# The orders of all four engines in the steady slots and in the first nine slots, and the keys' epsilon as a column of the tile of squares

### What is the reference?

```python
def xattn(h, ctx, Wq, Wk, Wv, Wo, gq, gk):       # h: layernorm of x; 8 batches of 128 rows, 16 heads of 128
    q = rmsnorm((h @ Wq).reshape(B, Sq, H, D), gq)     # x * rsqrt(mean(x*x) + 1e-5) * g
    k = rmsnorm((ctx @ Wk).reshape(B, Skv, H, D), gk)
    v = (ctx @ Wv).reshape(B, Skv, H, D)
    attn = softmax(einsum('bqhd,bkhd->bhqk', q, k) / sqrt(D))
    return einsum('bhqk,bkhd->bqhd', attn, v).reshape(B, Sq, H * D) @ Wo
...
x = x + xattn(layernorm(x), ctx_1024, Wq, Wk, Wv, Wo, gq, gk)
x = x + ffn(layernorm(x), ...)    # gelu(x @ Wg) * (x @ Wu) @ Wd, weights in 4-bit codes with scales
```

### Which lines change?

The lists of all four engines and of the loads are put in another order, in the slots written out by hand (nine instead of seven) and in the loop. The keys' scaling changes as well: ScalarE's squares carry the factor 1/D, a column of the tile of squares holds epsilon and is summed with them, so that `key_means` and the tile `kms` go away; GpSimd takes the power of the sum. The constant factor that was in the epsilon and the root moves into the two halves of the keys. The last turn of the first layernorm (part 6), which stood in the loop, is written out by hand; `ln2_variance` is cut in two; the signs, magnitudes and joins of the codes stay as they were, at other places. The lists of the first slots, reordered in the same way for all four engines, are shown for the loads, for ScalarE's and for VectorE's beginning only.

```diff
-        k_sq = sb("k_sq", [P, HG, T], F32)
+        k_sq = sb("k_sq", [P, HG, T + 1], F32)
...
-        kms = sb("kms", [P, 4, HG], F32)
...
-        LAST = NS + 4
-        LEAD = 7
+        LAST = NS + 7
+        LEAD = 9
...
+        def chunk_at(s):
+
+            return {7: 0, 19: 1, 30: 2}.get(s)
 
...
                      wo_v[:, 8 * i:8 * i + 8, :])
 
             load_wk(0)
+            load_wk(1)
             load_ct(0, 2)
-            load_wk(1)
             load_wk(2)
+            load_wk(3)
             load_wq(0)
-            load_wk(3)
             load_wq(1)
             load_wo(0)
             load_wv()
+            load_cx(0, 2)
             load_wq(2)
             load_x()
-            load_cx(0, 2)
-            load_cx(2, B)
             load_wq(3)
             load_ct(2, B)
             load_wo(1)
+            load_cx(2, B)
 
             for g in range(NG):
                 sp.wait_ge(lo_done[f"wk{g}"], 1)
...
+            nc.gpsimd.memset(k_sq[:, :, T:T + 1], EPS).then_inc(eps_set, 1)
...
             def key_root(t):
-                pool.wait_ge(k_meansq, t + 1)
-                nc.gpsimd.tensor_tensor(k_rstd[:, t % 4, :], kms[:, t % 4, :], mhalf[:, 0:HG],
+                pool.wait_ge(k_summed, t + 1)
+                nc.gpsimd.tensor_tensor(k_rstd[:, t % 4, :], kss[:, t % 4, :], mhalf[:, 0:HG],
                                         ALU.pow).then_inc(k_rstd_done, 1)
...
             for s in range(LEAD, LAST):
-                if valid(s - 1):
-                    normalise_weights(s - 1)
-                if valid(s + 1):
-                    square_low(s + 1)
-                if valid(s + 3):
-                    key_root(s + 3)
                 if batch_end(s - 6):
-                    ln2_root((s - 6) // NG)
                     ln2_norm_tile((s - 6) // NG)
-                if valid(s + 1):
-                    query_root(s + 1)
-                piece = slot_weights(s)
+                piece = slot_weights(s + 1)
                 if piece:
                     c, n, part_n = piece
                     weights(c, n, P * part_n, P * part_n + P)
+                if valid(s + 1):
+                    query_root(s + 1)
+                if valid(s):
+                    normalise_weights(s)
+                if valid(s + 2):
+                    square_low(s + 2)
+                if batch_end(s - 5):
+                    ln2_root((s - 5) // NG)
+                if valid(s + 4):
+                    key_root(s + 4)
             ln2_root(B - 1)
...
                 need(act, scores, t - NK + 1)
-                nc.scalar.activation(k_ring[:, t % NK, 0, :], T_BANK[:, :], ACT.Copy, scale=S_K).then_inc(kt_hi, 1)
+                nc.scalar.activation(k_ring[:, t % NK, 0, :], T_BANK[:, :], ACT.Copy,
+                                     scale=S_K / (S_W * S_C)).then_inc(kt_hi, 1)
 
             def square_keys(t):
                 act.wait_ge(k_proj, t + 1)
                 need(act, k_summed, t)
-                nc.scalar.activation(k_sq[:, :, :].rearrange("p h d -> p (h d)"), k_bank(t)[:, :],
-                                     ACT.Square, scale=1.0 / (S_W * S_C)).then_inc(k_squared, 1)
...
-            split("ct_a")
             split("wk0")
             split("wk1")
+            split("ct_a")
             split("wk2")
+            split("wk3")
             square_keys(0)
             split("wq0")
+            ln_high(0)
             square_keys(1)
-            split("wk3")
-            ln_high(0)
+            split("wq1")
             square_keys(2)
-            split("wq1")
+            queries_high(0)
+            square_queries(0)
             keys_high(0)
             square_keys(3)
...
             for s in range(LEAD, LAST):
-                if valid(s - 1):
-                    exponentials(s - 1)
-                if valid(s + 1):
-                    queries_high(s + 1)
-                if valid(s - 2):
-                    weights_high(s - 2)
-                if valid(s + 1):
-                    square_queries(s + 1)
+                if valid(s + 2):
+                    keys_high(s + 2)
                 if valid(s - 3):
                     mix_high(s - 3)
-                if valid(s + 3):
-                    square_keys(s + 3)
-                if valid(s + 2):
-                    keys_high(s + 2)
-                if ln_slot(s):
-                    ln_high(ln_slot(s))
                 if batch_end(s - 7):
                     ln2_high((s - 7) // NG)
-                for c in range(3):
-                    if slot_part(s) == (c, 0):
-                        scales_high(c)
-                if s == NS:
-                    gelu(0)
-                if s == NS + 1:
-                    hidden_high(0)
-                    gelu(1)
-                if s == NS + 2:
-                    hidden_high(1)
+                if valid(s):
+                    exponentials(s)
+                if s in (NS + 1, NS + 2):
+                    hidden_high(s - NS - 1)
+                if s in (NS, NS + 1):
+                    gelu(s - NS)
+                if valid(s - 1):
+                    weights_high(s - 1)
+                if valid(s + 2):
+                    queries_high(s + 2)
+                if valid(s + 2):
+                    square_queries(s + 2)
...
 
             def sum_keys(t):
                 dve.wait_ge(k_squared, t + 1)
+                if t == 0:
+                    dve.wait_ge(eps_set, 1)
                 nc.vector.reduce_sum(kss[:, t % 4, :], k_sq[:, :, :], AX_X).then_inc(k_summed, 1)
-
-            def key_means(t):
-                dve.wait_ge(k_summed, t + 1)
-                nc.vector.tensor_scalar(kms[:, t % 4, :], kss[:, t % 4, :], 1.0 / (D * k_c2), EPS / k_c2,
-                                        ALU.mult, ALU.add).then_inc(k_meansq, 1)
 
             def keys_low(t):
                 dve.wait_ge(kt_hi, t + 1)
-                nc.vector.scalar_tensor_tensor(out=k_ring[:, t % NK, 1, :], in0=T_BANK[:, :], scalar=S_K,
+                nc.vector.scalar_tensor_tensor(out=k_ring[:, t % NK, 1, :], in0=T_BANK[:, :],
+                                               scalar=S_K / (S_W * S_C),
...
                 nc.vector.bn_aggr(ln2_small[:, 0:2], ln2_raw[:, :]).then_inc(ln2_mean, 1)
+
+            def ln2_variance(b):
                 dve.wait_ge(ln2_mean, b + 1)
                 nc.vector.tensor_scalar(ln2_small[:, 2:3], ln2_small[:, 1:2], EPS, None,
                                         ALU.add).then_inc(ln2_var, 1)
@@ -848,41 +874,44 @@
                                                in1=xt_hi[:, :, cols], op0=ALU.mult,
...
             split("wk0")
             ln_norm_tile(0)
+            split("ct_a")
             split("wk1")
             split("wk2")
             gain()
+            ln_norm_tile(1)
             sum_keys(0)
-            ln_norm_tile(1)
-            key_means(0)
             split("wq0")
+            ln_low(0)
             sum_keys(1)
             normalise_keys(0)
-            key_means(1)
-            ln_low(0)
+            split("wq1")
             sum_keys(2)
-            split("wq1")
+            normalise_keys(1)
...
+            ln2_variance(0)
             for s in range(LEAD, LAST):
-                if batch_end(s - 5):
-                    add_attention((s - 5) // NG)
-                if valid(s + 2):
-                    normalise_keys(s + 2)
-                if valid(s - 2):
-                    weights_low(s - 2)
-                if valid(s):
-                    row_tops(s)
-                if valid(s + 1):
-                    queries_low(s + 1)
-                if valid(s):
-                    negate_tops(s)
-                if valid(s + 3):
-                    sum_keys(s + 3)
-                if batch_end(s - 6):
-                    ln2_variance((s - 6) // NG)
-                if valid(s + 3):
-                    key_means(s + 3)
-                if ln_slot(s):
-                    ln_low(ln_slot(s))
                 if batch_end(s - 7):
                     ln2_low((s - 7) // NG)
-                if valid(s + 2):
-                    keys_low(s + 2)
-                part_s = slot_part(s)
-                if part_s:
-                    decode(*part_s)
-                if valid(s - 3):
-                    mix_low(s - 3)
+                if chunk_at(s - 1) is not None:
+                    join_codes(chunk_at(s - 1), 0)
+                if chunk_at(s - 3) is not None:
+                    join_codes(chunk_at(s - 3), 1)
+                if chunk_at(s) is not None:
+                    mask_codes(chunk_at(s), 0)
+                if chunk_at(s - 2) is not None:
+                    mask_codes(chunk_at(s - 2), 1)
+                if chunk_at(s + 1) is not None:
+                    copy_codes(chunk_at(s + 1))
+                if valid(s + 3):
+                    normalise_keys(s + 3)
+                if s in (NS + 1, NS + 2):
+                    hide(s - NS - 1)
+                if valid(s + 1):
+                    query_means(s + 1)
```

(381 more changed lines are left out.)

121 lines of the change are left out of this document (48 added, 73 removed).

### What does the profiler show before the change?

One profiled execution on the slowest core, in us unless ns is written; L12 is line 12 of the kernel. 1 busy time (PEld: TensorE's weight loads), 2 busy tenths in 40 slices (PEclk: granted clock), 3 DMA queues, 4 the chain that ended last, 5 costly groups with the idle time before them and its releaser, 6 DMA issues.

```text
span 343.8 us, 8451 instructions
## 1 busy us (share of the span) xinstructions
PE 326.2 (95%) x3076; PEld 240.9 (70%) x3076; DVE 269.1 (78%) x576; ACT 229.9 (67%) x559; POOL 221.5 (64%) x226
## 2 busy tenths in 40 slices
PE   0799999999999999999999979899999999999995
PEld 0478878878888888888888855565556655566554
DVE  3999999999999989999999794684468557834353
ACT  3899999989999999999999884233324243232321
POOL 2489989878879798798898974288027805560000
PEclk9999999999999999999999999999999999999999
DMA  7996310101010101010100000000000000000011
GB/s 201 404 365 231 148 48 3 49 3 48 2 47 3 48 2 49 2 49 2 49 2 2 2 1 3 0 2 0 2 0 0 2 0 2 1 2 0 1 63 61
DMA packets 9961, 16.28 MB, mean 47 GB/s; under 512 B 1728, under 2 KB 6976, under 8 KB 9664
## 3 DMA queue, kind: packets, MB, share of 16 engines
q1 hardware_dynamic: 9360, 15.47, 13.2%
q10 hardware_dynamic: 560, 0.26, 0.3%
HBM read 14.68 MB, written 1.05 MB: 46 GB/s over the span
## 4 chain that ended last, share of the span: by engine, by line
PE 74%; DVE 12%; issue 6%; POOL 3%; DMA 2%; ACT 2%; SPq 0%; DVEq 0%; POOLq 0%; ACTq 0%
PE bank L1094 22%; PE bank L1096 22%; PE bank L1095 22%; PE bank L1145 4%; PE bank L1154 3%; DMA stage<-wk 2%; DVE m_lo L757 1%; DVE kn L768 1%; DVE kss L803 1%; DVE k_ring L812 1%; DVE bank L775 1%; DVE kms L807 1%; POOL ffn L423 1%; POOL xn L405 1%; PE bank L1235 1%
## 5 line engine op out<-in xcount | busy, mean ns | idle before, releaser
L537 ACT ACTIVATE prob<-bank,neg_top,q_rstd 128x128 f32<-128x128 f32 x128 | 57.3, 474 | 0.4 <-DVE neg_top L780 0.4
L423 POOL TENSOR_TENSOR ffn<-stage,sc_hi 128x512 f16<-128x512 f16 (+1 forms) x30 | 32.0, 1083 | 37.6 <-DVE stage L865 37.6
L585 ACT ACTIVATE prob<-bank 128x512 f32<-128x512 f32 x32 | 19.1, 596 | 53.0 <-PE bank L1096 53.0
L890 DVE SCALAR_TENSOR_TENSOR bank<-bank,prob 128x512 f32<-128x512 f32 x32 | 22.3, 698 | 35.1 <-ACT prob L585 35.1
L1094 PE MATMUL bank<-xt_hi,ffn 128*128 128x512 f16 x128 | 48.5, 379 | 0.0
L1095 PE MATMUL bank<-xt_lo,ffn 128*128 128x512 f16 x128 | 48.5, 379 | 0.0
L1096 PE MATMUL bank<-xt_hi,ffn 128*128 128x512 f16 x128 | 48.5, 379 | 0.0
L1094 PE MATMUL bank<-xt_hi,wq_hi 128*128 128x128 f16 x256 | 44.6, 219 | 0.3 <-DVE q_ring L797 0.3
L1095 PE MATMUL bank<-xt_lo,wq_hi 128*128 128x128 f16 x256 | 44.5, 219 | 0.0
L1096 PE MATMUL bank<-xt_hi,wq_lo 128*128 128x128 f16 x256 | 44.5, 219 | 0.0
L394 POOL TENSOR_TENSOR q_rstd<-qms,mhalf 128x4 f32<-128x4 f32 x32 | 33.0, 1032 | 16.3 <-DVE qms L824 15.5
(11 more groups left out here) (114 smaller groups left out, 1019.1 us busy)
## 6 DMA issues: line engine op xcount, KB each, us to landing
stage<-packed SPq DMA_DIRECT2D x1, 3072.0 KB, 10.9
stage<-scales SPq DMA_DIRECT2D x64, 48.0 KB, 2.0
stage<-wq SPq DMA_DIRECT2D x4, 512.0 KB, 8.1
stage<-wo SPq DMA_DIRECT2D x2, 1024.0 KB, 9.8
stage<-wk SPq DMA_DIRECT2D x4, 256.0 KB, 5.8
stage<-wv_t SPq DMA_DIRECT2D x1, 1024.0 KB, 12.3
out<-x_sb SPq DMA_DIRECT2D x8, 128.0 KB, 1.8
x_sb<-x SPq DMA_DIRECT2D x1, 768.0 KB, 11.3
```

What stands on the lines that cost most here:

```text
L423: ins = nc.gpsimd.tensor_tensor(dst[:, :, k], mags[:, :, k], sc[:, k].unsqueeze(1).broadcast_to([P, 2, b - a]), ALU.mult)
L537: ins = nc.scalar.activation(prob[:, t % 2, h], S_BANK[t % 2][:, h], ACT.Exp, scale=q_rstd[:, t % 4, i:i + 1], bias=neg_top[:, t % 4, i:i ...
L585: nc.scalar.activation(prob[:, u % 2, :], bank[GATE[u % 2]][:, :], ACT.Gelu_apprx_tanh, scale=1.0 / (S_F * S_X)).then_inc(gelued, 1)
L890: nc.vector.scalar_tensor_tensor(out=up[:, :], in0=up[:, :], scalar=S_I / (S_F * S_X), in1=prob[:, u % 2, :], op0=ALU.mult, op1=ALU.mult). ...
```

### How long did it take before?

| what | value |
|---|---|
| time, median of 3 runs | 346.46 us (346.21 to 347.18) |
| the profiled execution: time, span | 345.61 us, 343.8 us |
| TensorE busy | 326.2 us, 95% |
| VectorE busy | 269.1 us, 78% |
| ScalarE busy | 229.9 us, 67% |
| GpSimd busy | 221.5 us, 64% |
| granted TensorE clock | 0.999 |

### Did it help?

| | before | after |
|---|---|---|
| time, median (range) | 346.63 us (345.57 to 347.18), 6 runs | 342.97 us (342.44 to 343.33), 6 runs |
| the profiled execution: time, span | 345.61 us, 343.8 us | 343.33 us, 341.5 us |
| VectorE busy | 269.1 us | 262.7 us |
| TensorE busy | 326.2 us | 324.5 us |
| first matmul starts | 7.88 us | 8.88 us |

A forecast was written before the change was run, and what follows sets the result against it. The prediction took VectorE as full in the first slots and TensorE as setting the pace from slot 9. Terms of -2.5, -1.0 and +0.5 us summed to -3.0 us, giving 343.4 us, range 340.0 to 347.2.

The forecast's parts named there:

- the start: Before the first matmul: splitting the context's piece after two pieces of the keys' weights adds a ScalarE split, +0.5 us.
- the hand-over from attention to the feed-forward part: Where attention passes to feed-forward: the first tile's gates, ahead of the late weights, fill some TensorE idle time, -1.0 us.
- The step on the first nine slots: Before slot 9: VectorE is full, twelve keys' means of 0.38 us go and each key's chain shortens, -2.5 us.
- A new order can't make the steady slots shorter: From slot 9 on: TensorE sets the pace, so reordering the same matmuls can only break these slots; no gain.
- The way to the other side: Steady slots: a too-close hand-off makes TensorE wait 0.15 us in some 24 slots, +3.6 us, 347.1 us; slower given 0.18.

### Why was the prediction right in its time and wrong in its parts?

The prediction said 343.4 us (340.0 to 347.2), faster; 342.97 us was measured, a ratio of 0.9903. The sum of -3.0 us came out near the measured -3.4, and that was luck: its terms did not. In stages the traces give -0.2 us up to slot 10 (predicted -2.0 with the start), -0.7 from there to slot 28 (predicted nothing), -3.1 from there to the last matmul (predicted -1.0) and +0.7 behind it (predicted nothing), together -3.3. The first of these is read from the kernel that is the change with only its hand-over put back in the old order: up to slot 28 it is the change's program, and its start at half speed was as short as that of the kernel before.

**The main cause of the gain is the hand-over from attention to the feed-forward part.** With the new order up to slot 28 and the old one behind it, the kernel took 346.17 us, 3.2 us more than the change and no less than the kernel before (a ratio of 1.0015, 0.9992 to 1.0038). In the traces of before and after the stretch from slot 28 to the last matmul shrank by 3.1 us, and TensorE's idle time from 190 to 232 us fell from 3.4 to 0.6 us. The prediction had this term at 1.0 us; it read 2.2 us of idle time in one slice of 20 us and took under half. It missed the idle time on either side of that slice, and that the other engines' order changed as well: ScalarE's scales (0.54 us of the chain) moved behind the exponentials of part 30, VectorE's masks (0.36 and 1.11 us of the chain) off the way of the last low halves. Its reason, that the early gates fill TensorE's idle time, was half of it. With TensorE's old order alone put back in the hand-over the kernel took 345.67 us, with the old order of the other three engines alone 345.86 us: the gain needs both.

**The step on the first nine slots failed.** It said that VectorE is full there, that twelve means of 0.38 us go, and that 2.5 us come out. The means did go, and VectorE's busy time fell by 6.4 us in all. Ahead of slot 10 their going is worth 1.1 us in the old order: with the epsilon column, the old first nine slots and the new order behind them TensorE reached slot 10 at 80.0 us, the kernel before at 81.1, both with the same nine matmuls at half speed. The new order of the first slots gives that back. Four profiled kernels have it and differ only behind slot 28; they reached slot 10 at 80.9, 81.7, 82.0 (the change) and 83.1 us, as TensorE's start at half speed was short or long. In time, the kernel with the old first nine slots took 341.65 us in four runs, 1.3 us less than the change (1.2 by the ratios). The column alone, in the old orders, gave a ratio of 0.9999 (0.9982 to 1.0017): what it wins ahead of slot 10 goes in the hand-over (155.2 us from slot 28 to the last matmul, against 154.7) and in the end behind it (4.4 against 3.7 us). Yet within the new order the column matters more: with the means put back the kernel took 345.89 us, 2.9 us more, lost ahead of slot 10, which it reached at 84.6 us. Busy time taken off a full engine was no measure of the gain in either direction. The traces show other waits of TensorE in each order; whether the means' own time on VectorE or the longer way from sum to root decides was not taken apart.

**The start was named with the right sign and at half its size, and TensorE had made it up by 17.2 us.** The context's piece is split behind two pieces of the keys' weights; that was put at 0.5 us. The first matmul starts 1.0 us later, at 8.88 us:

```profile
PE bank L1155 <- DVE ct_lo L779: 8.9, 1, 8.9
```

TensorE now waits for the context's low half and no longer for the keys' weights. But the products of Wv and Wo wait for Wv's transfer. The new first slots with a short start (first matmul at 8.69 us) and the old ones (at 7.80 us) have both issued the same matmuls ahead of these products, and start them at 17.19 us. The wait there, first in the new first slots, then in the old:

```profile
PE bank L1821 <- DMA stage<-wv_t: 0.3, 1, 0.3
```

```profile
PE bank L1821 <- DMA stage<-wv_t: 1.2, 1, 1.2
```

So for TensorE the 1.0 us between these two at slot 10 arises behind 17.2 us. Whether the later first keys still hold up the other engines there was not taken apart from the order.

**"A new order can't make the steady slots shorter" was wrong by a little.** They went from 5.73 to 5.69 us, and from slot 10 to slot 28 TensorE gained 0.7 us though it shows no idle time in either kernel. Before, the turn of the weights followed eight matmuls of one column (the sums of the queries' squares), and now it follows the projection of the queries; the four pieces of the turn in the chain went from 0.50 to 0.44 us together. All six traces with the new steady order have the shorter stretch between the two slots (103.6 to 103.7 us), the two with the old one 104.3 and 104.4. That it is the place of the turn that does this was not shown; no kernel moved it alone.

**The end was not in the sum, and costs 0.7 us.** Behind the last matmul the kernel before takes 3.7 us and the change 4.4: the last store lands 2.5 us after its issue instead of 1.8, with an instruction transfer beside it. All six profiled kernels without the keys' means have this, and neither of the two with them; that the transfer is the cause was not shown.

**The way to the other side did not come.** It was that a hand-off in the new steady order is too close and costs TensorE 0.15 us a slot. No steady slot of after has a wait of TensorE: it is busy 20.00 of 20 us in every slice from 80 to 180 us.

The masks show one more thing. The piece for chunk 2 that took 1.20 us (beside GpSimd's scaling of the weights) took 0.35 us for a later chunk, with GpSimd idle; GpSimd's scaling beside the long one took 1.25 us, the 31 others 1.03 to 1.05. In the kernel before, first VectorE's two, then GpSimd's:

```profile
202.44 1.20 DVE L859 TENSOR_SCALAR stage<-code 128x768 uint16<-128x768 uint16 x1
...
249.35 0.35 DVE L859 TENSOR_SCALAR stage<-code 128x768 uint16<-128x768 uint16 x1
```

```profile
202.17 1.25 POOL L378 TENSOR_TENSOR pn<-prob,rden 128x512 f32<-128x512 f32 x1
```

VectorE's instruction ends at 203.64 us, 0.22 us behind GpSimd's end at 203.42. The Trainium skill, "SBUF — State Buffer", section "Who interferes with whom", says that VectorE and GpSimd share one pair of ports, and that a `tensor_scalar` in a 2-port mode is blocked for as long as a GpSimd instruction holds them; the trace agrees here, 1.20 us against 0.35. It does not for every GpSimd instruction: beside GpSimd's power of four elements a partition, which had begun before and took 1.09 us, the same instruction took 0.35 us too:

```profile
142.58 0.35 DVE L859 TENSOR_SCALAR stage<-code 128x768 uint16<-128x768 uint16 x1
```

```profile
141.88 1.09 POOL L389 TENSOR_TENSOR k_rstd<-kms,mhalf 128x4 f32<-128x4 f32 x1
```

So a small decode instruction on the way of the last parts can cost more than its own length while GpSimd works on a wide tile. How much of the hand-over's gain comes from the place of the masks was not measured apart from the rest of the order.

### What carries over to other kernels?

When all orders of a kernel are redrawn, cut both traces at points where the same matmuls have been issued, and book the gain by stages; a sum that comes out right can hide a stage that lost, here the first nine slots (about 1 us to be had by keeping the old ones), and an end that grew by 0.7 us. In the stage where a full pipeline runs dry, read who releases each wait of the bounding engine rather than its idle time in one slice, and look for work of a later stage (scales, masks) queued ahead of the last parts. Orders of several engines are one thing: with either half of the new hand-over and not the other, the kernel was no faster than before (345.67 and 345.86 us).

### What was not expected of the hardware?

TensorE starts at half speed, and for how long differs between executions of the same code. The matmuls of 512 columns at the start are 0.43 us apart, later ones 0.22 us: by columns that is 1.2 GHz against 2.4 GHz, while the granted clock reads 1.00 in both stretches (8.9 to 13.5 us, and 17 to 19 us). The chain of after, at the first matmuls and from 17 us on:

```profile
9.47 0.43 PE bank L1156
9.90 0.43 PE bank L1157
...
17.40 0.22 PE bank L1156
17.62 0.22 PE bank L1157
```

In the execution with TensorE's old hand-over, which up to slot 28 is the same program as after, the 24 matmuls of the first queries still stood 0.11 us apart, in the counterpart with the other engines' old hand-over 0.06 us. The chain of each, in that order:

```profile
15.46 0.11 PE bank L1798
15.57 0.11 PE bank L1799
15.68 0.11 PE bank L1797
```

```profile
15.26 0.06 PE bank L1798
15.31 0.06 PE bank L1799
15.37 0.06 PE bank L1797
```

The first of the two reached slot 10 at 83.1 us, the second at 81.7. After itself reached it at 82.0 us, and the kernel with the whole hand-over of before, where the last two of the first nine matmuls were already faster, at 80.9. These four are one program up to there, so single traces of it differ by 2.1 us at slot 10, and the 0.9 us between before and after at that point is no loss that they show. What carries the reading of the first slots is the 1.3 us of the timed runs with the old first nine slots, and the 1.0 us between the traces with a short start.
